# ScalarE's eight norm pieces spread one per chunk over a head, and two of GpSimd's low halves placed later

**Trace summary.** One profiled execution on the slowest core, in us unless ns is written; L12 is line 12 of the kernel. 1 busy time (PEld: TensorE's weight loads), 2 busy tenths in 40 slices (PEclk: granted clock), 3 DMA queues, 4 the chain that ended last, 5 costly groups with the idle time before them and its releaser, 6 DMA issues.

```text
span 573.5 us, 11485 instructions
## 1 busy us (share of the span) xinstructions
PE 552.1 (96%) x4182; PEld 344.5 (60%) x4182; DVE 426.9 (74%) x771; ACT 350.8 (61%) x694; POOL 472.8 (82%) x231
## 2 busy tenths in 40 slices
PE   8999998999999999999999899899999999999996
PEld 7865554666665665566766565466666566555554
DVE  5789986676677796677678788667668777776686
ACT  4526668666666557766567555866666555665772
POOL 3608899899999998989999998988999999989600
PEclk8999999999999999999999999999999999999999
DMA  8450133324234323213333422332323432351112
GB/s 302 98 124 18 40 84 85 80 64 91 56 92 114 76 65 84 67 42 81 85 75 110 102 58 58 84 77 67 90 56 95 112 75 66 84 155 31 30 38 93
DMA packets 34487, 47.37 MB, mean 83 GB/s; under 512 B 13248, under 2 KB 25024, under 8 KB 34432
## 3 DMA queue, kind: packets, MB, share of 16 engines
q1 hardware_dynamic: 34336, 46.52, 33.1%
q10 hardware_dynamic: 96, 0.13, 0.1%
HBM read 7.74 MB, written 2.20 MB: 17 GB/s over the span
## 4 chain that ended last, share of the span: by engine, by line
PE 81%; DVE 6%; POOL 5%; ACT 4%; issue 2%; DMA 1%; DVEq 0%; ACTq 0%; POOLq 0%
PE score_q L1077 21%; PE acc L1103 19%; PE score_t L1057 19%; PE misc L1131 11%; POOL psums L604 5%; PE acc L1120 4%; DVE max_part L784 3%; ACT probs L717 2%; PE acc L1131 1%; DVE rden L804 1%; PE score_t L1131 1%; PE acc L1185 1%; PE score_q L1057 1%; ACT v_next L662 1%; DVE qk L912 1%
## 5 line engine op out<-in xcount | busy, mean ns | idle before, releaser
L784 DVE TENSOR_REDUCE max_part<-score_q 128x1 f32<-128x512 f32 x512 | 329.8, 684 | 117.2 <-PE score_q L1077 115.3
L717 ACT ACTIVATE probs<-score_t 128x512 f32<-128x512 f32 x496 | 283.3, 600 | 188.7 <-PE score_t L1057 182.5
L604 POOL TENSOR_TENSOR psums<-psums,probs 128x1024 f32<-128x1024 f32 x154 | 367.0, 2383 | 21.6 <-ACT probs L717 1.6
L1077 PE MATMUL score_q<-k_stack,q_stack 96*128 96x512 f32 x512 | 217.1, 428 | 3.4 <-DVE max_part L784 3.0
L1057 PE MATMUL score_t<-q_stack,k_stack 97*128 97x512 f32 x496 | 203.4, 412 | 6.4 <-ACT probs L717 5.9
L1077 PEld LDWEIGHTS score_q<-k_stack,q_stack 96*128 96x128 f32 x512 | 96.3, 189 | 70.9 <-issue 30.9
L1103 PE MATMUL acc<-probs,v_now 128*32 128x256 f32 x2048 | 137.2, 385 | 0.7 <-DVE head_out L828 0.7
L1057 PEld LDWEIGHTS score_t<-q_stack,k_stack 97*128 97x128 f32 x496 | 94.0, 190 | 47.8 <-ACT probs L717 35.5
L604 POOL TENSOR_TENSOR psums<-probs 128x1024 f32<-128x1024 f32 x30 | 71.5, 2383 | 29.9 <-ACT probs L717 26.7
L1103 PEld LDWEIGHTS acc<-probs,v_now 128*32 128x32 f32 x2048 | 53.8, 109 | 63.9 <-issue 37.3
L623 POOL TENSOR_TENSOR xs<-probs,xs 128x512 f32<-128x512 f32 x1 | 1.3, 1276 | 28.1 <-ACT probs L770 28.1
(11 more groups left out here) (140 smaller groups left out, 428.9 us busy)
## 6 DMA issues: line engine op xcount, KB each, us to landing
q_stack<-qk_hi SPq DMA_DIRECT2D x62, 128.0 KB, 2.4
k_stack<-qk_hi SPq DMA_DIRECT2D x62, 128.0 KB, 2.4
attn<-head_out SPq DMA_DIRECT2D x124, 64.0 KB, 2.1
q_stack<-qk SPq DMA_DIRECT2D x31, 128.0 KB, 2.4
k_stack<-qk SPq DMA_DIRECT2D x31, 128.0 KB, 2.4
rden<-inverse_denominators SPq DMA_DIRECT2D x26, 128.0 KB
v_now<-v_next SPq DMA_DIRECT2D x6, 512.0 KB, 3.2
xs<-in_x SPq DMA_DIRECT2D x4, 512.0 KB, 6.2
```

What stands on the lines that cost most here:

```text
L604: nc.gpsimd.tensor_tensor(total, probs[:, 0, :] if a == 1 else total, probs[:, a, :], ALU.add).then_inc(sum_done, 1)
L717: nc.scalar.activation(probs[:, c, HALF * u:HALF * u + HALF], score_bank(i, h, c, u)[:, :], ACT.Exp, scale=SCALE).then_inc(exp_done, 1)
L784: nc.vector.tensor_reduce(max_part[:, h % 2, piece:piece + 1], score_q[(UNITS * h + k) % MAXBANKS][:, :], AX_X, ALU.max, negate=True).then ...
L1077: nc.tensor.matmul(score_q[g % MAXBANKS][:, :], q_stack[0:PARTS, slot, P * c:P * c + P], k_stack[0:PARTS, slot, HALF * u:HALF * u + HALF], ...
```

**Old kernel.**

- median of 3 runs: 575.24 us (574.99 to 575.79)
- the profiled execution: 575.38 us, span 573.5 us
- TensorE matmul busy: 552.1 us (96%)
- GpSimd busy: 472.8 us (82%)
- VectorE busy: 426.9 us (74%)
- ScalarE busy: 350.8 us (61%)
- granted TensorE clock: 0.996
- chain that ended last, by engine: PE 81%, DVE 6%, POOL 5%, ACT 4%, issue 2%

**Computes.**

```python
    x = x + _L0_conv_ref(_gn(x), ...)   # 1x1 q, k, v projections with bias, 8 heads of 32, softmax, projection
    x = x + _L1_conv_ref(_gn(x), ...)   # the same form with other weights
```

```python
        attn = jnp.einsum('bhct,bhcs->bhts', q, k) * SCALE
        attn = jax.nn.softmax(attn, axis=-1)
        out = jnp.einsum('bhts,bhcs->bhct', attn, v)
        out = _conv1x1(out.reshape(b, c, h, w), Wp, bp)
```

**Modification.** Block 1's second piece goes from (3, 2, 0) to (3, 3, 0) and its first from (3, 1, 1) to (3, 2, 0); blocks 2 and 3 move one chunk on, the last piece to (3, 7, 0). GpSimd's third low half goes behind addition 4 of head 3, which is the last of that head, and its fourth behind addition 1 of head 4. Nothing else changes: the same instructions run on each engine, in another order.

```diff
 NORMED = [(t, u) for u in range(HALVES) for t in range(CT)]
-NORMED_AT = [((3, 0, 0), (3, 1, 0)), ((3, 1, 1), (3, 2, 0)),
-             ((3, 3, 0), (3, 4, 0)), ((3, 5, 0), (3, 6, 0))]
-LOW_AFTER = [(3, 1), (3, 2), (3, 3), (3, 4)]
+NORMED_AT = [((3, 0, 0), (3, 1, 0)), ((3, 2, 0), (3, 3, 0)),
+             ((3, 4, 0), (3, 5, 0)), ((3, 6, 0), (3, 7, 0))]
+LOW_AFTER = [(3, 1), (3, 2), (3, 4), (4, 1)]
```

**Forecast.** In head 3 of the first three passes TensorE was taken as bound by its own matmuls. ScalarE 0 plus GpSimd's lateness 3 x 0.4 = 1.2 us, of which 0.9 taken, gave 576.1 us, range 574.6 to 577.2.

**Effect.** The edit hardly moved the run time (+0.19%).

| | before | changed |
|---|---|---|
| median of 12 runs each | 575.17 us | 576.51 us |
| ratio, 95% interval | | 1.0019 (1.0010 to 1.0028) |
| span of the profiled execution | 573.5 us | 575.3 us |
| chain that ended last: PE / POOL | 81% / 5% | 74% / 13% |

The changed kernel is 1.3 us slower: small, but its interval does not touch 1. What else changed is waits.

The account below looks back on a forecast made before the run.

Parts of the forecast that it names:

- ScalarE's spread: Heads 3 to 7, first three passes: moving norm pieces from chunk 1 towards chunk 7 changes nothing for TensorE; worth 0.
- The low half had been free ahead of the wait: Head 3: GpSimd's last low half, 1.29 us, ran before a 2.23 us wait for head 4's exponentials, so cost nothing.
- The move costs 1.29 us behind the wait: GpSimd, from head 4: 1.29 us moves behind the wait, idle 0.64 and 0.23 us absorb 0.87, about 0.4 us remains.
- The other two passes absorb more: The other two of the first three passes may have more GpSimd idle time, so 0.9 us taken of 1.2.
- TensorE pays the lateness in full at the last sum of head 7: End of head 7, first three passes: TensorE already waits (3.1 us in all), so later sums add 3 x 0.4 us.
- The rival: TensorE's 0.72 us wait in head 3 goes in three passes, later low half absorbed: about 573.2 us; faster, chance 0.18.

**Why the prediction was right.**

The cause: the change puts one 1.27 us subtraction of GpSimd behind its wait for head 4's exponentials instead of ahead of it. From head 5 on GpSimd adds without a break, and TensorE waits for its last sum after head 7, so what the subtraction delays there delays the kernel. TensorE's wait for that sum grew by 1.2 us over three passes (3.1 to 4.4 us as the profile rounds them), and the time by 1.3 us (575.17 to 576.51, ratio 1.0019, 1.0010 to 1.0028). The forecast was 576.1 us, by a cost of 0.9 us on that path. With the subtraction alone put back ahead of the wait, and everything else of the change kept, the kernel took 575.36 us; with GpSimd's two subtractions moved and ScalarE's order left alone it took 576.67.

The path and the direction were right. The size came near partly by luck, since three terms of the sum were off and two of them nearly cancel.

- **ScalarE's spread is worth nothing: right.** The prediction reasoned that the piece taken out of chunk 1 lay in the shadow of TensorE: the exponential behind it started 0.04 us after its score was ready. After the change ScalarE is idle for 0.57 us in the place of the piece, and TensorE's later wait of 0.72 us is unchanged, as a norm piece and the copy that evacuates `head_out` still stand before the exponential that it waits for. The piece that was added in chunk 7 shows no cost either: with ScalarE's pieces spread and the late low half back in head 3, the kernel took 575.36 us beside 575.25.
- **The low half had been free ahead of the wait: right.** It used 1.29 us of what is otherwise a wait of 3.3 us; the wait was 2.23 us with it and 3.29 without it.
- **The move costs 1.29 us behind the wait, of which idle times of 0.64 and 0.23 us absorb 0.87, so 0.4 us remains: right in kind, both terms too large.** An addition that directly follows another starts 0.15 to 0.17 us after its end in these traces (six of 2.38 us take 15.04). That gap is part of both idle times and can't be used, so 0.49 + 0.06 = 0.55 us was absorbed. The same gap makes the subtraction cheaper: standing between two additions it fills one, and put off the second addition by 1.05 us only (3.59 us behind the first instead of 2.54). 1.05 less 0.55 is 0.50 us, which is what the stretch from head 4's first addition to head 5's shows, 18.30 to 18.80 us in pass 0. The errors of 0.24 and 0.32 us nearly cancel, and that is luck.
- **The other two passes absorb more, hence 0.9 instead of 1.2 us: wrong.** This discount was a guess without a row behind it. The stretch grew by 0.79 and 0.49 us in passes 1 and 2 (about 0.3 us of the former is a late start in the kernel before), neither of them clearly less than the 0.50 of pass 0. The undiscounted sum of 1.2 us is nearer to the 1.3 measured; three times 0.50 would be 1.5 us, which the interval of the time (0.6 to 1.6 us) holds too.
- **TensorE pays the lateness in full at the last sum of head 7: right.** It waited 0.95, 0.96 and 1.23 us there before, and 1.32, 1.45 and 1.58 after the change, 0.35 to 0.5 more in each pass. A second low half moved behind the same wait has neither idle time nor a gap left to fill, and it cost 4.0 us more (580.49 us) against 3 x 1.24 = 3.7.
- **The rival, that the wait of 0.72 us would go and the kernel be faster (given as 573.2 us; three times 0.72 makes it 573.1), did not happen** for the reason in the first point.

The same chain also limits what can be won there: with one addition less in head 4 the kernel took 575.27 us, 1.2 us less than the changed one and the same as before. Of the 2.53 us of work taken away a pass only 0.50 counted in pass 0, since GpSimd then waits 2.20 us for the exponentials of head 5.

On the length of the additions themselves: an addition of 128 x 1024 takes 2.38 us on GpSimd in all of these traces. The Trainium skill, "GPSIMD Engine Reference", section "Elementwise — side-by-side cycle accounting", gives about 2.6 cycles per element for a two-input operation; at the 1.2 GHz which it reckons with there this is an estimate of 2.2 us for 1,024 elements, so the trace agrees with it but for 0.2 us, and seven additions of 2.53 us start to start fill 17.7 us of a head.

**What to carry to other kernels.**

In an engine that alternates between waiting for others and being waited for, as GpSimd does here, look for free room ahead of its own wait: put side work there. Cost a move behind it by how far the work puts off the next instruction, less the idle time that is left up to where the engine no longer rests, without the gaps that stand between its instructions anyway, in every pass. Before giving such an engine less work, look for its next wait, since what is gained up to there is lost in it: of 2.53 us, 2.03 were. And taking an instruction out from between two steps gains nothing where the second step already starts as soon as its input is ready.

**What was unexpected of the hardware.**

In two profiles the granted TensorE clock fell behind TensorE's longest wait for GpSimd. Stretches of the changed kernel (us, busy us of each engine, PEclk, DMA share, GB/s):

```profile
450.00:455.00 5.00, 3.42 (x32) 1.84 (x31) 1.87 (x5) 1.48 (x4) 4.69 (x3) 1.00 0.96 222
455.00:460.00 5.00, 5.00 (x27) 2.97 (x27) 4.83 (x8) 2.75 (x5) 4.71 (x3) 0.66 0.22 53
```

The granted clock was 0.66 in the second stretch, so for part of it at 1.2 GHz rather than 2.4; TensorE had been idle for 1.58 us up to 453.68. The 0.6 us that TensorE waited for VectorE at 459.71 in the kernel before is not there in the changed one, presumably because TensorE was itself slower. The kernel with two late low halves shows 0.83 between 180 and 190, behind a wait of 1.59 us; between the first additions of heads 1 and 2 GpSimd then needed 212.80 - 196.73 = 16.07 us, where it took 210.51 - 195.28 = 15.23 us in the changed kernel. The profiled execution of the kernel before, whose waits there are at most 1.23 us, has no such fall, nor have the changed kernel's waits of 1.32 and 1.45; but the low halves alone had a wait of 1.59 us and no fall (and took 576.67 us), and the kernel with two late low halves had two more waits, of 1.57 and 1.58 us, without one. So the length of that wait alone does not decide it.

Nor is a fall the cause of the 1.3 us. Among executions whose mean granted clock is 0.998 or more, the kernel before has a median of 575.21 us (15 of 24) and the changed one of 576.47 (5 of 12). A fall can come in the kernel before too, it seems: two of its 24 executions have mean clocks of 0.994 and 0.993 and took 576.66 and 577.10 us, where the others, at 0.995 or more, took 574.55 to 575.79.

It explains why the two profiled spans differ by 1.8 us, more than the medians. From the end of the third wait to the end of the span the changed kernel took 575.3 - 453.68 = 121.6 us, the kernel before 120.6 and the low halves alone, without a fall, 120.7, so the fall cost about 1.0 us. Three delays of 0.5 us and this fall, less the 0.65 us by which this execution was ahead at head 3, make 1.8. Whether falls add to the 4.0 us of the second low half is not settled, but it looks so: its one execution at a mean clock of 0.999 took 579.69 us, 3.2 over that median of 576.47, and the three at 0.994 and 0.995 took 580.02 to 581.25.
